# Reordering the instruction lists of a fused FFN, scan and FFN kernel

### Which function is being tuned?

```python
def fp4_linear(x, w):                     # both sides rounded to an FP4 grid, in blocks of 16
    return jnp.einsum('bsk,nk->bsn', fp4_quant_dequant(x), fp4_quant_dequant(w))

def _L0_ffn_ref(x, w_gate, w_up, w_down): # 256 -> 704 -> 256
    h = jax.nn.silu(fp4_linear(x, w_gate)) * fp4_linear(x, w_up)
    return fp4_linear(h, w_down)

def _L0_attn_ref(x, W_in, b_in, W_dt1, b_dt1, W_dt2, b_dt2, A, D):   # N = 16 states
    BC = x @ W_in + b_in
    Bm, Cm = (BC[..., :N], BC[..., N:])
    dt = jax.nn.softplus((x @ W_dt1 + b_dt1) @ W_dt2 + b_dt2)
    tmp = A * dt[..., None]
    A_bar = jnp.exp(tmp)
    B_barX = jnp.expm1(tmp) / tmp * dt[..., None] * Bm[:, :, None, :] * x[..., None]
    _, h = jax.lax.associative_scan(combine, (A_bar, B_barX), axis=1)
    return jnp.sum(h * Cm[:, :, None, :], axis=-1) + D * x

# x: 32 sequences of 512 tokens, 256 channels, float32
x = x + 0.5 * _L0_ffn_ref(_layernorm(x), w_gate, w_up, w_down)
x = x + _L0_attn_ref(_layernorm(x), ...)
x = x + 0.5 * _L0_ffn_ref(_layernorm(x), w_gate, w_up, w_down)
```

### What does the change do?

The four engine lists and the list of the DMA queue (`SP`) are replaced by others. Every list holds the same pieces as before, each once; the code of every piece, all buffers and all semaphore waits are the same. In its author's words the new lists were placed with the mutual wait of VectorE's fp16 products and copies with GpSimd's operations counted in.

```diff
--- before.py
+++ after.py
@@ -26,38 +26,38 @@
 
 ORDER = {
     "PE": """
-    S.c0 S.k0 S.k1 A.gu0 S.w0 S.w1 S.e0 S.e1 S.w2 A.gu1 A.gu2 S.w3 S.c1 S.p0 S.p1 S.w4 S.w5 A.gu3 S.w6 S.w7 S.p2
-    S.c2 A.gu4 A.gu5 S.c3 S.w8 S.p3 S.p4 S.w9 A.gu6 S.p5 S.c4 S.p6 A.gu7 C.gu0 S.w10 S.w11 S.p7 S.c5 S.p8 S.p9
-    S.w12 C.gu1 A.dn0 S.w13 C.gu2 S.c6 S.w14 S.w15 C.gu3 S.p10 A.dn1 C.gu4 S.w16 S.w17 S.p11 A.dn2 S.p12 C.gu5
-    S.c7 A.dn3 S.c8 S.p13 C.gu6 S.w18 C.gu7 S.c9 S.p14 S.w19 S.w20 S.p15 S.p16 S.p17 C.dn0 S.w21 S.w22 C.dn1
-    S.w23 S.c10 R.xt0 S.w24 S.w25 R.rb0 S.c11 S.p18 S.p19 R.bt0 S.p20 S.w26 S.c12 S.p21 S.w27 S.p22 S.p23 R.z0
-    S.w28 S.w29 S.c13 C.dn2 S.w30 S.c14 S.p24 S.p25 S.p26 S.p27 S.w31 S.c15 S.p28 C.dn3 S.p29 S.p30 S.p31
+    S.k0 S.k1 A.gu0 S.c0 S.w0 A.gu1 S.w1 S.w2 S.w3 A.gu2 S.e0 S.e1 S.p0 S.w4 S.w5 S.p1 S.c1 A.gu3 S.w6 S.p2 S.c2
+    A.gu4 A.gu5 A.gu6 S.c3 S.p3 S.p4 S.p5 S.w7 S.w8 S.w9 S.w10 S.p6 A.gu7 C.gu0 S.p7 S.c4 S.w11 S.w12 C.gu1 S.w13
+    S.c5 A.dn0 C.gu2 S.c6 S.p8 S.w14 C.gu3 C.gu4 S.w15 S.p9 S.p10 S.p11 C.gu5 S.w16 A.dn1 C.gu6 S.c7 S.w17 A.dn2
+    C.gu7 S.w18 S.w19 S.c8 A.dn3 S.p12 S.p13 S.p14 S.w20 S.p15 S.c9 S.w21 S.p16 S.p17 S.c10 S.p18 S.p19 S.w22 S.w23
+    S.p20 S.p21 S.c11 R.xt0 S.w24 S.w25 C.dn0 S.c12 S.w26 S.w27 R.rb0 S.w28 R.bt0 S.p22 S.c13 S.p23 C.dn1 S.w29 R.z0
+    S.p24 S.p25 S.p26 S.c14 S.w30 C.dn2 S.w31 S.c15 S.p27 S.p28 S.p29 S.p30 C.dn3 S.p31
     """,
     "DVE": """
-    S.k0 S.k1 S.g0 S.g1 S.p0 A.hid0 S.p1 C.xa0 C.xa1 A.hid1 C.xs0 A.am0 S.g2 A.hid2 S.g3 S.p2 S.g4 S.p3 C.xm0
-    S.g5 C.xm1 S.g6 A.hid3 A.am1 A.qs0 A.hid4 S.p4 S.p5 S.g7 A.hid5 C.qy0 C.qy1 A.qm0 A.qm1 S.p6 S.p7 S.g8 S.g9
-    A.hid6 S.p8 S.p9 A.hid7 A.am2 A.am3 A.qs1 A.qv0 S.g10 S.g11 C.hid0 S.p10 S.p11 A.qm2 A.qm3 S.g12 A.qv1
-    C.hid1 S.g13 C.am0 A.res0 A.qv2 C.hid2 S.p12 S.g14 S.g15 C.hid3 C.am1 A.res1 S.p13 C.qs0 A.qv3 S.g16 S.g17
-    C.qm0 C.hid4 A.res2 C.qm1 C.hid5 S.p14 S.p15 C.am2 C.qv0 A.res3 C.hid6 S.p16 S.p17 S.g18 C.hid7 C.qv1 C.am3
-    C.qs1 S.g19 S.g20 C.res0 S.p18 S.p19 C.qm2 S.g21 S.g22 C.res1 S.g23 S.p20 S.p21 S.g24 S.g25 N.xa0 N.xa1
-    S.p22 S.p23 R.tb0 N.xs0 C.qm3 C.qv2 R.sc0 R.cb0 S.p24 S.g26 S.g27 S.p25 S.g28 S.p26 S.p27 C.qv3 N.xm0 N.xm1
-    C.res2 S.g29 S.p28 S.p29 S.g30 S.g31 N.qy0 S.p30 S.p31 C.res3 R.dt0 N.qy1 S.y0
+    S.k0 S.k1 A.hid0 S.g0 S.p0 A.hid1 S.g1 S.g2 C.xa0 C.xa1 S.p1 C.xs0 S.g3 A.hid2 S.g4 S.g5 C.xm0 C.xm1 S.p2 S.p3
+    A.hid3 A.am0 A.am1 A.qs0 A.hid4 S.p4 S.p5 A.hid5 C.qy0 C.qy1 A.qm0 A.qm1 S.g6 S.g7 A.hid6 S.g8 S.p6 S.g9 S.g10
+    A.qv0 A.hid7 S.p7 A.am2 A.am3 C.hid0 A.qs1 S.p8 S.g11 S.p9 S.g12 A.qm2 C.hid1 S.p10 S.p11 S.g13 A.qv1 S.p12
+    C.hid2 A.qm3 C.am0 C.hid3 A.qv2 C.am1 A.res0 C.qs0 C.hid4 S.g14 S.p13 S.g15 S.g16 C.hid5 A.res1 C.qm0 A.qv3
+    C.am2 C.hid6 C.qm1 S.p14 S.p15 S.g17 A.res2 C.hid7 C.am3 C.qv0 S.g18 A.res3 C.qs1 S.p16 S.g19 S.p17 S.g20 S.p18
+    S.p19 S.g21 S.p20 S.p21 S.g22 S.g23 C.qv1 C.qm2 C.qm3 S.p22 S.p23 S.g24 S.g25 S.g26 C.qv2 S.p24 S.p25 N.xa0
+    N.xa1 C.res0 S.g27 N.xs0 R.cb0 R.tb0 R.sc0 S.p26 S.g28 S.p27 S.g29 C.res1 C.qv3 S.p28 S.p29 N.xm0 S.g30 C.res2
+    S.p30 S.g31 R.dt0 N.qy0 N.xm1 S.p31 C.res3 S.y0 N.qy1
     """,
     "ACT": """
-    S.b0 S.b1 S.b2 S.d0 S.d1 C.sq0 S.d2 A.gu0 C.ln0 A.gu1 A.gu2 S.d3 S.b3 S.d4 S.d5 S.d6 C.ax0 C.ax1 S.d7 S.d8
-    A.gu3 A.gu4 S.b4 S.b5 A.gu5 A.ah0 A.sh0 A.ah1 S.d9 S.d10 A.gu6 A.gu7 S.b6 S.b7 C.gu0 A.sh1 S.d11 S.d12 S.d13
-    S.d14 A.ah2 A.ah3 S.d15 C.gu1 C.gu2 S.b8 C.gu3 S.d16 S.d17 S.d18 C.sh0 S.d19 C.gu4 C.ah0 S.b9 C.ah1 C.gu5
-    S.b10 S.b11 S.b12 C.gu6 R.sq0 C.gu7 S.d20 S.d21 S.d22 N.sm0 S.d23 C.ah2 R.ln0 N.sq0 S.d24 S.d25 C.sh1 R.xt0
-    N.ln0 S.b13 R.rb0 S.d26 C.ah3 S.d27 R.ch0 S.b14 S.b15 S.d28 S.d29 S.d30 N.ax0 N.ax1 S.d31 R.z0 R.xh0
+    S.b0 S.b1 S.b2 S.d0 S.d1 S.d2 S.d3 A.gu0 C.sq0 A.gu1 S.b3 C.ln0 A.gu2 S.d4 S.d5 S.d6 C.ax0 S.d7 C.ax1 A.gu3 S.b4
+    S.b5 A.gu4 A.gu5 A.ah0 A.sh0 A.ah1 A.gu6 S.d8 S.b6 S.d9 S.d10 S.d11 A.gu7 C.gu0 S.d12 S.d13 S.d14 A.sh1 C.gu1
+    A.ah2 A.ah3 S.b7 C.gu2 S.b8 S.b9 C.gu3 C.gu4 S.d15 S.d16 S.d17 C.sh0 C.gu5 C.ah0 C.gu6 C.ah1 S.b10 S.b11 C.gu7
+    S.d18 S.d19 S.d20 S.d21 S.b12 S.b13 C.sh1 R.sq0 S.d22 S.d23 S.d24 N.sm0 R.ln0 C.ah2 S.d25 C.ah3 N.sq0 S.d26
+    S.d27 R.xt0 S.b14 N.ln0 R.rb0 R.ch0 S.d28 S.d29 R.xh0 S.d30 S.d31 N.ax0 S.b15 N.ax1 R.z0
     """,
     "POOL": """
-    S.bl0 C.mn0 S.bl1 S.bl2 C.ln0 S.bl3 S.bl4 S.bl5 C.xv0 C.xv1 S.bl6 C.mx0 S.bl7 C.mx1 A.mv0 A.mv1 A.sl0 A.mh0
-    A.mh1 A.qp0 A.sl1 A.mv2 A.mv3 A.qp1 A.mh2 A.mh3 A.qp2 S.bl8 S.bl9 A.qp3 C.sl0 C.mv0 C.mv1 C.mh0 C.mh1 R.mn0
-    S.bl10 C.qp0 C.qp1 R.ln0 S.bl11 C.mv2 N.mn0 S.bl12 S.bl13 C.mh2 N.ln0 C.sl1 S.bl14 S.bl15 C.mv3 C.qp2 C.mh3
-    N.xv0 N.xv1 C.qp3 N.mx0 N.mx1 R.xl0
+    S.bl0 C.mn0 S.bl1 S.bl2 C.ln0 S.bl3 S.bl4 S.bl5 C.xv0 C.xv1 S.bl6 C.mx0 C.mx1 A.mv0 A.mv1 A.mh0 A.sl0 S.bl7
+    A.qp0 S.bl8 A.mh1 S.bl9 A.sl1 A.mv2 A.mv3 A.qp1 A.mh2 A.qp2 A.mh3 A.qp3 C.sl0 C.mv0 C.mv1 C.mh0 C.qp0 C.mh1
+    R.mn0 S.bl10 S.bl11 C.sl1 C.mv2 C.qp1 R.ln0 C.mv3 N.mn0 S.bl12 S.bl13 C.mh2 N.ln0 S.bl14 S.bl15 C.qp2 N.xv0
+    N.xv1 C.mh3 C.qp3 R.xl0 N.mx0 N.mx1
     """,
     "SP": """
-    S.keep0 C.tx0 C.tx1 A.ht0 A.ht1 A.ht2 A.ht3 N.load0 C.ht0 C.ht1 C.ht2 C.ht3 N.tx0 N.tx1 C.store0
+    C.tx0 A.ht0 S.keep0 C.tx1 A.ht1 A.ht2 A.ht3 C.ht0 N.load0 C.ht1 C.ht2 C.ht3 N.tx0 C.store0 N.tx1
     """,
 }
```

### What does the profiler show before the change?

The page is one execution under the profiler, slowest core; times in us unless marked ns, Lnnn a source line. Parts: engine busy times, 40 slices in busy tenths (PEclk is TensorE's granted clock), DMA queues, the critical chain, the costliest instruction groups (busy, mean ns, idle before and its releaser), DMA issues. The chain is left out here.

```text
span 3718.8 us, 79121 instructions
## 1 busy us (share of the span) xinstructions
PE 3165.1 (85%) x28460; PEld 2385.1 (64%) x28460; DVE 3420.9 (92%) x5419; ACT 2997.0 (81%) x6314; POOL 2867.6 (77%) x2488
## 2 busy tenths in 40 slices
PE   0589988889988888888898988889989888898885
PEld 0266766666766666666666766666666666666663
DVE  6499999999999999999999999999999999999994
ACT  1488888888888888888988878888888888888872
POOL 2458877788877788888887878777888888888754
PEclk9799999999999999999999999999999999999997
DMA  2112222222222232222222222222222222222211
GB/s 37 29 33 48 57 47 47 53 47 54 57 48 49 51 61 43 54 55 49 53 54 58 44 53 53 48 49 58 46 52 59 47 53 50 58 57 43 51 34 41
DMA packets 551005, 184.01 MB, mean 49 GB/s; under 512 B 511319, under 2 KB 546264, under 8 KB 550616
## 3 DMA queue, kind: packets, MB, share of 16 engines
q1 hardware_dynamic: 550616, 178.96, 22.9%
HBM read 19.16 MB, written 16.78 MB: 10 GB/s over the span
## 5 line engine op out<-in xcount | busy, mean ns | idle before, releaser
L797 DVE TENSOR_TENSOR_SCAN state<-w_ps,decay 128x512 f32<-128x512 f32 x1024 | 1210.5, 1208 | 60.8 <-PE w_ps L1322 60.1
L1246 PE MATMUL gu_ps<-wgu,qxT 128*128 128x352 f16 x6144 | 1035.9, 319 | 126.3 <-ACT gate L1065 65.2
L1322 PE MATMUL w_ps<-bdif,x_parts 128*128 128x129 f16 (+1 forms) x12288 | 854.9, 222 | 128.4 <-DVE state L797 114.1
L1322 PEld LDWEIGHTS w_ps<-bdif,x_parts 128*128 128x128 f16 x12288 | 767.9, 99 | 238.6 <-issue 180.1
L1246 PEld LDWEIGHTS gu_ps<-wgu,qxT 128*128 128x128 f16 x6144 | 574.2, 99 | 517.7 <-ACT gate L1065 86.1
L1132 ACT ACTIVATE decay<-dt,A_sb 128x512 f32<-128x512 f32 x1024 | 686.8, 711 | 76.5 <-DVE state L797 44.7
L807 DVE SCALAR_TENSOR_TENSOR c_state<-state,inv_A,rep_ps 128x512 f32<-128x512 f32 x1024 | 722.9, 737 | 7.2 <-PE rep_ps L1332 3.7
L504 POOL TENSOR_TENSOR bdif<-dif,B_lo 128x516 f16<-128x516 f16 x512 | 535.7, 1059 | 171.4 <-PE w_ps L1322 171.3
L1342 PE MATMUL y_ps<-ident,c_state 128*128 128x128 f32 x4352 | 605.1, 276 | 45.6 <-DVE c_state L807 45.6
L1120 ACT ACTIVATE bdif<-dif,B_tok 128x129 f16<-128x129 f16 x2048 | 628.9, 393 | 0.0
L1342 PEld LDWEIGHTS y_ps<-ident,c_state 128*128 128x128 f32 x4352 | 497.9, 141 | 98.5 <-DVE c_state L807 59.3
(11 more groups left out here) (162 smaller groups left out, 4140.6 us busy)
## 6 DMA issues: line engine op xcount, KB each, us to landing
x_in<-in_L_attn_x SPq DMA_DIRECT2D x32, 512.0 KB, 3.8
x_s<-x_a SPq DMA_DIRECT2D x32, 512.0 KB, 3.8
out<-x_out SPq DMA_DIRECT2D x32, 512.0 KB, 3.2
qhT<-qh SPq DMA_TRANSPOSE x256, 3.5
qxT<-qx SPq DMA_TRANSPOSE x128, 3.1
hid<-in_L_ffn_w_gate SPq DMA_DIRECT2D x1, 704.0 KB
bdif<-in_L_ffn_w_up SPq DMA_DIRECT2D x1, 704.0 KB
val<-in_L_ffn_w_down SPq DMA_DIRECT2D x1, 704.0 KB, 13.1
```

Source lines behind the costliest of these rows:

```text
L797: v.tensor_tensor_scan(state[:, n % 2, gi, :], w_ps[:, gi, :], decay[:, n % 2, gi, :], 0.0, ALU.add, ALU.mult).then_inc(state_ready.sem, 1)
L1246: last = te.matmul(gu_ps[:, m, 0:FH], qxT[:, t // 2, 4 * (t % 2) + xp * G + c], wgu[:, c, wp, a:a + FH], start=begin, stop=end)
L1322: last = te.matmul(w_ps[:, gi, t * P:t * P + wide], x_parts[:, seq % 2, xp, t, gi * P:(gi + 1) * P], bdif[:, n % NB, t, bp, 0:wide], start ...
```

### What were the times without the change?

| what | kernel before |
|---|---|
| time, median of 2 runs | 3717.33 us |
| the profiled execution's own time | 3720.62 us |
| its span | 3718.8 us |
| busy PE (matmul) | 3165.1 us, 85% |
| busy DVE (VectorE) | 3420.9 us, 92% |
| busy ACT (ScalarE) | 2997.0 us, 81% |
| busy POOL (GpSimd) | 2867.6 us, 77% |
| scans, VectorE, line 797 | x1024, 1208 ns each |
| product with the high scales, VectorE, line 734 | x256, 987 ns each |
| mean granted TensorE clock | 0.962 of full speed |

### What happened to the run time?

The edit cost 3.5% of the run time.

The new lists make the kernel slower: 3834.63 us, the median of 11 runs (3828.56 to 3841.57), against 3713.15 us for the kernel before in 10 runs (3676.05 to 3735.1). The ratio is 1.0347, with a 95% interval of 1.0318 to 1.0376.

A forecast was written before the change was run, and what follows sets the result against it. The prediction took VectorE to bound the steady state; 0.6% from less stretched fp16 products, with waits counted as even, gave 3717 x (1 - 0.006) = 3695 us, range 3625 to 3765 us.

The forecast's parts named there:

- VectorE bounds the steady state, and other engines have more room: In a 1200 us steady-state stretch VectorE is busy 1144.83 us, idle 55.2 us (4.6%); other engines have more room.
- The new lists recover a bit over half of the time by which products are stretched, 7 of every 1200 us: VectorE's 128x704 fp16 products: of 11.4 us of stretch in 1200, some 7 us (0.6%) comes back.
- The smaller fp16 products and copies hold about as much again: VectorE's smaller fp16 products and copies may hold about as much recoverable stretch as the 11.4 us in 1200, an estimate.
- The waits come out even: VectorE's waits, ceiling 55.2 us in 1200: a new order trades old waits for new ones, so no net change.
- The strongest way to the other side: Scans or hidden products late, VectorE idle 55.2 to about 85 us in 1200: 3810 us; over 2% slower: chance 0.09.

### Why was the prediction wrong?

The prediction was 3695 us with a range of 3625 to 3765 us; the kernel took 3834.63 us, 3.5% more than before.

**The main cause of the outcome.** In the new order about a third of VectorE's products with the high scales (fp16, 128x704) and half of its scalings of the block maxima (128x88) start as a GpSimd operation begins or just after, and are held until it ends. The product's mean went from 987 to 1300 ns and the scaling's from 320 to 688 ns, together 127.3 us over the kernel, where the span grew by 103.7 us. In 1200 us of the steady state, 31 of 85 products took 1.67 to 2.21 us, each behind a GpSimd operation that had begun 0.05 to 0.26 us earlier; of 88 in the old order none took over 1.19 us. With both replaced by reductions that read one tensor and are not held (the multiplication by the high scale and the factor and floor of the scale left out), the new order took 3711.24 us, 0.9997 of the kernel before. The same replacements in the old order, which had 41.5 us of such length to lose, gave 3765.59 us. In either comparison the whole loss is gone.

- **"VectorE bounds the steady state, and other engines have more room": right for the new order.** VectorE was busy for 92% before and for 93% after, and the span of the new kernel followed its busy time: 136.5 us of busy time taken away took 116.7 us off the span. For the old order it holds less well: with the two kinds replaced there VectorE was busy 11.6 us less and the kernel took 52 us more, while it waited longer for TensorE.
- **"The new lists recover a bit over half of the time by which products are stretched, 7 of every 1200 us": this is the step that failed.** The mechanism was named rightly, that the same product took 0.83 us in one place and 1.18 in another. Its direction was taken from what the change was said to do, not from where the new lists put the products. The trace before showed 0.960 us in the mean against 0.83 at best, so the old order had little left to give (11.4 us in 1200) and much to lose, as the GpSimd operation that holds it takes 1.5 us. In the same 1200 us of the steady state the mean became 1306 ns: where a gain of 7 us was counted, 85 products lost about 85 x 0.35 = 29 us.
- **"The smaller fp16 products and copies hold about as much again": the wrong instructions.** The smaller fp16 products came out level, 142.5 us after 144.5 over the kernel. The second largest share, 47.1 us, came on an fp32 scaling of 88 columns that was not in the estimate at all. It takes 0.26 us alone and up to 1.24 us beside a GpSimd operation that began with it. A short instruction can lose several times its own length.
- **"The waits come out even": wrong, on the good side.** VectorE's idle time fell by 38.9 us. The wait of the scans for their matmuls fell from 60.8 to 23.7 us and that of the second FFN's residual from 38.6 to 10.0 us; that of the hidden products (the FFN's gate times its up projection) rose from 64.8 to 78.7 us. With the two kinds unheld in both orders, the new one took 3711 us and the old one 3766 us, so nothing shows the new one to be worse as an order of dependencies. Counting the waits as even rested on no row of the trace; its error softened the loss.
- **The strongest way to the other side was given as growing idle time, 85 us in 1200 and 3810 us.** The time came close (3834.63 us) by luck, as the cause was another: the idle time in that stretch was 43.3 us (1200 - 1156.66), less than the 55.2 before.

Two things stay open. The same two replacements made the old order slower, 3765.59 us, with the scans' wait for matmuls at 117.4 us instead of 60.8 and TensorE's mean granted clock at 0.944 of full speed instead of 0.962. Whether the wait or the clock came first was not tried. And why lists that were made with this mutual wait counted in have more of it is not known, as what the placement had assumed was not tried. The traces only show how narrow the margins are: a product held for 1.45 us starts 0.07 us behind the GpSimd operation, a scaling held for about 0.95 us starts together with it, and in the old order with VectorE time added, of two products 0.05 and 0.06 us behind the same GpSimd operation, one made GpSimd wait and the other waited itself.

### What carries over to other kernels?

When two engines hold each other up, read the lengths of identical instructions in the timeline before and after a reorder, beside the waits: a hold is recorded as busy time, and a busy time that grows at an equal instruction count is a sign of it. If the instructions of the engine that sets the time are near their shortest length already, a new order has more to lose there than to gain, so look at where each of them would start against the other engine's operations, and not at the intention of the order. Taking single holds away by moving pieces pays only in part: five moves took 135.8 us off the held instructions and 46.7 us off the kernel.

### What did the runs show of the hardware?

- A VectorE `tensor_scalar` with one fp32 input, 88 columns wide, is held by GpSimd just as a product of two tensors is: 260 ns with no GpSimd operation running, 1.21 us when it starts with one of 1.15 us. The Trainium skill, "VectorE: DVE Perf Modes", section "Mode 2×_2P — use both read ports for one tensor", says that `tensor_scalar` from SBUF to SBUF with an even outermost dimension reads its one input through both ports, in fp32 too. It would so need the same ports as a product of two SBUF tensors, and the trace agrees, as 88 is even and the operation was held. A `tensor_reduce` of the same 88 columns took 236 to 243 ns in the mean in all runs that had it, in either order.
- Not every GpSimd operation holds for its recorded length: 11 such scalings that started with about 0.33 us left of a GpSimd operation on 4 columns (recorded as 1.02 us) took 0.27 us.
- The `reciprocal` of 88 fp32 columns, also SBUF to SBUF, was not held: 703 ns in the mean in both orders, and 0.70 us where it started 0.19 us behind a GpSimd operation of 1.17 us.
- The hold goes both ways. GpSimd's `grid` subtraction (line 551) took 1719 ns in the mean in the new order and 1525 ns with the product replaced. Two products that started 0.05 and 0.06 us behind it, in the same kernel, had opposite outcomes: 0.87 us with 2.31 for GpSimd, and 2.21 us with 1.52 for GpSimd.
- Holds are not additive. Freeing the products alone or the scalings alone gave 36 us each, both together 123 us; VectorE's busy time fell by 47.8, 52.3 and 136.5 us.
